# Begun sums moved from steps 15 to 21 into steps 10 to 16 of a graph kernel, constant products in steps 2 to 8, and the edge targets' load in two pieces

## The chip, the cores and the metric

The kernel runs on one core of one Trainium2 chip. The metric is the device time of one execution in microseconds (us); lower is better. The median of three runs of the kernel before is 1319.82 us (1316.94 to 1322.85). One further execution was profiled; all rows below come from it.

## The reference

Input are x (3125 nodes x 256), 53,125 edges sorted by target node (src, dst) with a type of 16 each, and small weights. Two layers follow each other, each added to x:

```
h = relu(layernorm(x))
# layer 1: attention over edges, 4 heads of 16
ZU = h @ U[k];  logit = <ZU[src], ZU[dst]> / 4
alpha = softmax of the logits over the edges of one target
agg = sum over edges of alpha * ZU[src];  back through U and Dmat, relu
x = x + that
# layer 2: relational sum and a GRU cell
h = relu(layernorm(x))
red = sum over edges of (h[src] + rel[type])
x = x + GRU(red, h)
```

## The kernel before, in words

**Windows.** The nodes are cut into 25 windows of 125. Since the edges are sorted by target, a window's edges lie in at most 18 tiles of 128 edges. All loops over windows are unrolled, so every engine has one long list of instructions in a fixed order, tied to the others by semaphores. "Step t" below is the call `attend(t)` on each engine, which handles window t of the attention layer; steps 1 to 22 use this function. In this document a step starts where VectorE subtracts the maxima from the logits (L1190).

**One step.** TensorE adds the dense part (L2216), makes the target rows of window t+1 by one-hot products (`target_rows`, L2033, 36 matmul records), sums the weighted rows of window t (`sum_rows`, L2166, 36 records), transposes rows and logits (L2174, L2181, L2040), and turns the means (`turn_means`, L2224). VectorE computes the weights V (L1195), one-hots and logits, waits for `sum_rows`, divides by the sums (`weigh`, from L1304 "den"), scans the logits of window t+1 (L1176, L1178), and ends with L1323 to L1332 and one-hot pairs. GpSimd starts 18 indirect gathers (L834, 128 rows each) for window t+3 as soon as V of window t is there; step 22 and later have none.

**Counts.** The second layer needs, for each window, the 125 x 3125 matrix of how often node s is a source for target d. It is made of 25 blocks of 125 columns. Steps 1 to 22 also compute these counts for windows 0 to 21 ("count products", `count_ahead`, L2238): seven groups 0 to 6 in a step, four matmuls each and one in the last. Each group waits for the pair one-hots that VectorE makes (L1109). ScalarE copies the groups out (`keep_staged`, L1799), and the SyncE queue (SP) stores them to DRAM (`store_counts`). TensorE's `target_rows` of the next step waits until the last group was copied. The page names the line of a helper where one records the operation.

**Begun sums.** red of a window is counts times the rows of h, which are kept as three bf16 parts ("thirds"). A block therefore costs three matmuls of 256 columns in the attention layer (`part_blocks`, L2113), or one of 512 and one of 256 in the second layer (`sum_blocks`, L2281 and L2280). To take work off the second layer, the sums of windows 0 to 20 are begun early: `begun(t)` says for how many of the 25 blocks. Windows 7 to 20 are begun two steps after their own step, straight from the staged counts (`begin_sum`): the first half between `sum_rows` and the transposes ("early blocks"), the rest after count group 4. Windows 0 to 6 are begun in steps 15 to 21, with 14 blocks each, from counts that are loaded back (`begin_sum_again`, `load_again`, the dictionary AGAIN). In those steps all 14 early blocks of the window two behind come before the transposes. All use the same half of PSUM bank 5, so each waits until ScalarE has copied the one before (`keep_part`), and SP stores it (`store_part`).

**SP's order.** In `prefetch(t)`: load the edge targets of window t+2 (`load_window`, L605, one broadcast load to 125 partitions) and its halo, load counts back, store counts, store parts, store own products, store h2. Behind that, in t = 2 to 5, `load_rows` loads edge rows of groups 2 and 3 (L525), which TensorE turns behind steps 4 and 6 (`turn_rows_of_edges`, L1964) and ScalarE copies (L1596) ahead of its next `exponentials` (L1637).

**Second layer.** `gru(t)` on each engine, for 25 windows. TensorE finishes the sum of window t+1 from block `begun(t+1)` on and computes the gates of window t between them. Windows 22 to 24 have nothing counted ahead.

## Time and profile before

| | |
|---|---|
| median of 3 runs | 1319.82 us |
| the profiled execution | 1316.35 us |
| its span, first to last instruction | 1314.5 us |
| mean granted TensorE clock | 0.77 of 2.4 GHz |
| TensorE matmul busy | 900.6 us (69% of the span) |
| VectorE busy | 635.1 us (48%) |
| ScalarE busy | 417.6 us (32%) |
| GpSimd busy | 473.8 us (36%) |
| moved by DMA | 119.17 MB, mean 91 GB/s |

The share of busy time is a mean over stages. The span falls into a setup of some 129 us, steps 0 to 24 of the attention layer up to about 1100 us, and the second layer. Times in rows are counted from the first instruction. "Idle before" in square brackets is how long the engine stood still ahead of the row, and what ended it; "issue" means that the profile shows nothing it waited for, "remote" that the releaser is unknown to it.

### The profile page before, as it was taken

How to read it: one execution, taken by the hardware profiler on the slowest of the kernel's cores; microseconds unless marked ns; L12 is line 12 of the kernel's file. 1: busy time of each engine (PE TensorE's matmuls, PEld its weight loads, DVE VectorE, ACT ScalarE, POOL GpSimd, SP SyncE). 2: the span in 40 equal slices, each digit the busy share in tenths (PEclk: the TensorE clock that was granted, in tenths of full speed). 3: DMA queues.
4: the chain of work that ended last, by engine and by line, in shares of the span. 5: the costliest groups of instructions: out<-in, count | busy, mean ns of one | idle time of the engine just before them, and what ended most of it. 6: DMA issues, size and time to landing. Idle time of an engine off the chain costs nothing.

```text
span 1314.5 us, 14623 instructions
## 1 busy us (share of the span) xinstructions
PE 900.6 (69%) x5101; PEld 701.9 (53%) x5101; DVE 635.1 (48%) x1329; ACT 417.6 (32%) x811; POOL 473.8 (36%) x525
## 2 busy tenths in 40 slices
PE   7611676654758665577655577558755989999996
PEld 6511554433646543465544476457645856666664
DVE  5402266544446653446633454345434673555773
ACT  6301044333334332334332333234223442111132
POOL 4774544444554333553334532353245000111100
PEclk9855567766576666768866788779767989999999
DMA  7434213222242332332323232133213224545510
GB/s 162 92 70 99 57 28 86 91 71 84 71 113 69 86 89 60 100 81 75 90 64 105 62 108 87 51 107 108 81 54 111 87 85 125 178 145 160 157 59 18
DMA packets 59392, 119.17 MB, mean 91 GB/s; under 512 B 16593, under 2 KB 36751, under 8 KB 56189
## 3 DMA queue, kind: packets, MB, share of 16 engines
q1 hardware_dynamic: 39810, 93.29, 22.6%
q0 software_dynamic: 18448, 24.82, 10.0%
q8 instruction: 43, 0.70, 0.2%
q10 hardware_dynamic: 1056, 0.07, 0.1%
q14 instruction: 35, 0.29, 0.1%
HBM read 81.34 MB, written 36.68 MB: 90 GB/s over the span
## 4 chain that ended last, share of the span: by engine, by line
PE 42%; DVE 19%; issue 17%; another core or an unknown queue 16%; ACT 3%; DMA 1%; SPq 1%; DVEq 0%; POOL 0%; ACTq 0%
PE bank L2113 10%; PE bank L2033 6%; DVE setup L1109 6%; PE bank L2166 6%; PE bank L2281 5%; PE bank L2311 3%; PE bank L2280 2%; DVE zus L1109 2%; PE bank L2312 1%; DVE oh L1097 1%; PE bank L2216 1%; DVE runs L1178 1%; PE bank L1936 1%; DVE L L1153 1%
## 5 line engine op out<-in xcount | busy, mean ns | idle before, releaser
L834 POOL DMA_INDIRECT shared<-zu_table,src_col x306 | 291.3, 952 | 371.5 <-DVE layer L1195 280.0
L834 POOL DMA_INDIRECT zs_third<-zu_table,src_col x144 | 136.8, 950 | 171.6 <-DVE layer L1195 129.8
L2166 PE MATMUL bank<-layer,oh 128*125 128x84 f32 x900 | 133.2, 304 | 70.6 <-issue 69.6
L1304 DVE TENSOR_SCALAR den<-bank 125x4 f32<-125x4 f32 x25 | 4.0, 161 | 349.0 <-remote 330.6
L2166 PEld LDWEIGHTS bank<-layer,oh 128*125 128x125 f32 x900 | 126.5, 221 | 69.6 <-issue 69.3
L2033 PEld LDWEIGHTS bank<-zus,shared 125*128 125x128 f32 x900 | 126.1, 227 | 15.3 <-issue 14.6
L2033 PE MATMUL bank<-zus,shared 125*128 125x64 f32 x900 | 127.9, 312 | 6.1 <-ACT setup L1799 3.4
L1109 DVE TENSOR_TENSOR setup<-iota_b,bank 128x500 bf16<-128x500 bf16 (+1 forms) x224 | 124.4, 609 | 2.3 <-PE bank L2238 2.1
L1717 ACT ACTIVATE turned<-bank 128x500 f32<-128x500 f32 x22 | 12.9, 587 | 326.3 <-PE bank L2181 213.4
L2238 PE MATMUL bank<-setup 128*125 128x125 bf16 x400 | 51.7, 253 | 81.7 <-issue 62.8
L1742 ACT ACTIVATE shared<-shared,node_id 125x2304 f32<-125x2304 int32 x25 | 55.4, 2216 | 141.8 <-remote 87.4
L2113 PE MATMUL bank<-wide,cnt_rows 125*125 125x256 bf16 x300 | 60.7, 347 | 55.8 <-issue 55.8
L2238 PEld LDWEIGHTS bank<-setup 128*125 128x125 bf16 x400 | 43.1, 163 | 104.5 <-issue 76.3
L2113 PEld LDWEIGHTS bank<-wide,cnt_rows 125*125 125x125 bf16 x300 | 47.6, 178 | 68.8 <-issue 68.7
L2113 PE MATMUL bank<-wide,setup 125*125 125x256 bf16 x225 | 44.0, 341 | 46.1 <-issue 46.1
L1799 ACT ACTIVATE setup<-bank 125x500 bf16<-125x500 f32 (+1 forms) x91 | 56.9, 679 | 45.6 <-PE bank L2238 44.8
L1150 DVE TENSOR_TENSOR layer<-shared,bank 128x512 f32<-128x512 f32 (+1 forms) x51 | 28.0, 549 | 86.8 <-remote 73.0
L2198 PE MATMUL bank<-whhT,turned 128*125 128x512 f32 x100 | 66.2, 749 | 0.0
L2113 PEld LDWEIGHTS bank<-wide,setup 125*125 125x125 bf16 x225 | 35.4, 175 | 56.8 <-issue 56.8
L1097 DVE SCALAR_TENSOR_TENSOR oh<-iota_w,win_first,bank 128x2250 f32<-128x2250 f32 x24 | 61.2, 2551 | 8.0 <-ACT bank L1753 8.0
L855 POOL DMA_DIRECT2D shared<-counts_table x22 | 11.7, 535 | 146.9 <-PE bank L2281 87.0
L1744 ACT ACTIVATE shared<-shared,ones 125x2304 f32<-125x2304 f32 x25 | 55.4, 2215 | 0.8
(253 smaller groups left out, 1736.3 us busy)
## 6 DMA issues: line engine op xcount, KB each, us to landing
shared<-in_edges SPq DMA_DIRECT2D x25, 1125.0 KB
own_table<-own_out SPq DMA_DIRECT2D x25, 375.0 KB
counts_table<-setup SPq DMA_DIRECT2D x13, 683.6 KB
shared<-own_table SPq DMA_DIRECT2D x14, 448.0 KB
counts_table<-cnt_rows SPq DMA_DIRECT2D x9, 683.6 KB
shared<-zu_table,src_col POOLq DMA_INDIRECT x306
zs_third<-own_table SPq DMA_DIRECT2D x7, 448.0 KB
h_table<-h2s SPq DMA_DIRECT2D x25, 125.0 KB
```

Source lines behind the costliest of these rows:

```text
L834: nc.gpsimd.indirect_dma_start(out=zs[t % 3][:, j * KR:(j + 1) * KR], out_offset=None, in_=zu_table, in_offset=bass.IndirectOffsetOnAxis(a ...
L1097: nc.vector.scalar_tensor_tensor(o, in0, win_first[:, bass.ds(t, 1)], col, ALU.add, ALU.is_equal).then_inc(oh_made, 1)
L1109: nc.vector.tensor_tensor(chunk(t, n, key)[:, 0:(b - a) * W].rearrange("p (g w) -> p g w", w=W), io, ps(3, 128, at + a, at + b).unsqueeze( ...
L1742: nc.scalar.activation(away, dst_bc[h], ACT.Abs, bias=node_id[0:W, t:t + 1], scale=-1.0).then_inc(away_made, 1)
L1744: nc.scalar.activation(ohT, away, ACT.Relu, bias=ones[0:W, :], scale=-1.0).then_inc(oht_made, 1)
L1799: nc.scalar.activation(staged_in(t).rearrange("p (a g d) -> p g a d", a=NW, g=BW)[:, a:b, :, :], ps(g % 2, W, 0, (b - a) * W).rearrange("p ...
L2033: last = mm(ps(c, 128, (j - a) * KR, (j - a + 1) * KR), ohT[:, j * 128:(j + 1) * 128], zus[0:W, t, :], start=True, stop=True)
L2113: last = mm(ps(5, W, 0, D), counts[:, a * W:(a + 1) * W], thirds(a)[:, m, :], start=a == 0 and m == 0, stop=a == begun(t) - 1 and m == 2)
L2166: last = mm(edge_sums(t), oh[:, h, j * W:(j + 1) * W], V[:, j, :], start=j == 0, stop=j == C - 1)
L2198: mm(ps(7, W, 0, 2 * D), rows, whhT[:, c, 0:2 * D], start=False, stop=c == CH - 1)
L2238: last = mm(ps(g % 2, W, k * W, (k + 1) * W), chunk(t, n, 0)[:, k * W:(k + 1) * W], chunk(t, n, 1)[:, k * W:(k + 1) * W], start=True, stop ...
L2281: last = mm(ps(bank, W, 0, 2 * D), rows, v[:, 0:2, :].rearrange("p m d -> p (m d)"), start=a == begun(t), stop=a == NW - 1)
```

## The change

The sums of windows 0 to 6 are begun in steps 10 to 16, one step for each, and with 9, 10, 10, 9, 8, 7 and 7 blocks (windows 1, 0, 2, 3, 4, 5, 6) where each had 14. They get the other half of bank 5. In those steps the reloaded blocks stand between count group 5 and count group 6; the second half of the sum two behind stays ahead of group 5. In the other steps this second half moves behind group 5. The early blocks of windows 7 to 18 are now `begun(t) // 2` (4, 4, 5, 5, 6, 6, 7 and so on) where they were 7, and 14 from window 13 to 18. A new function `keep_clock` puts 21 matmuls of a constant, whose results nobody reads, between groups 5 and 6 in steps 2 to 8 and 22. `load_window` loads partitions 0 to 111 and 112 to 124 with two DMAs. `load_rows` moves from the end of `prefetch(t)` to behind the window load of `prefetch(t + 1)`.

```
-        AGAIN = {15 + n: t for n, t in enumerate((1, 2, 3, 4, 5, 6, 0))}
+        AGAIN = {10: (1, 0, 9), 11: (0, 0, 10), 12: (2, 0, 10), 13: (3, 0, 9), 14: (4, 0, 8), 15: (5, 0, 7), 16: (6, 0, 7)}
+        BUSY = {**{t: 7 for t in range(2, 9)}, 22: 7}
+        RELOADED = [t for t, lo, hi in AGAIN.values() if lo == 0]
...
         def begun(t):
-            return 0 if t not in PARTS else min(t + 1, MOST) if t >= FOLLOW else MOST
+            return 0 if t not in PARTS else min(t + 1, MOST) if t >= FOLLOW else max(hi for n, lo, hi in AGAIN.values() if n == t)
 
         def early_blocks(t):
-            return MOST if t + 2 in AGAIN or t >= SINGLE else MOST // 2
+            return MOST if t >= SINGLE else begun(t) // 2
...
+        def part_sums(t):
+            return ps(5, W, D, 2 * D) if t in RELOADED else ps(5, W, 0, D)
...
             def load_window(t, h):
...
-                sp.dma_start(dst_bc[h], bass.AP(edges.tensor, one.offset, [[0, W], [1, SPAN]])).then_inc(l_bc[h], 16)
+                for lo, hi in SIXTEENTHS:
+                    sp.dma_start(dst_bc[h][lo:hi, :], bass.AP(edges.tensor, one.offset, [[0, hi - lo], [1, SPAN]])
+                                 ).then_inc(l_bc[h], 16)
...
             def prefetch(t, h):
                 load_window_behind(t, h)
-                if t in AGAIN:
-                    load_again(t)
+                for g in (2, 3):
+                    a, b = GROUPS[g]
+                    middle = (a + b) // 2
+                    if t == 2 * g - 1:
+                        load_rows(sp, g, a, middle)
+                    if t == 2 * g:
+                        load_rows(sp, g, middle, b)
+                if t in AGAIN and AGAIN[t][1] == 0:
+                    load_again(AGAIN[t][0])
...
-                begin_sum(t - 2, early_blocks(t - 2), MOST)
+                if t in AGAIN:
+                    begin_sum(t - 2, early_blocks(t - 2), MOST)
+                if counts:
+                    count_ahead(t - 1, 5)
                 if t in AGAIN:
                     begin_sum_again(t)
+                else:
+                    begin_sum(t - 2, early_blocks(t - 2), MOST)
+                    if t in BUSY:
+                        keep_clock(BUSY[t])
                 if counts:
-                    count_ahead(t - 1, 5)
                     count_ahead(t - 1, 6)
+
+            def keep_clock(blocks):
+
+                for n in range(3 * blocks):
+                    mm(ps(2, W, D, D + 2 * W).rearrange("p (a w) -> p a w", a=2), iota_b[:, :],
+                       iota_b[:, :].unsqueeze(1).broadcast_to([128, 2, W]), start=True, stop=True)
```

## Rows read from the trace of the kernel before

**Rows 1.** The page's second part: granted TensorE clock in 40 slices, tenths.

```profile
PEclk9855567766576666768866788779767989999999
```

**Rows 2.** Who waited for whom, whole span: total us, times, longest us.

```profile
DVE den L1304 <- remote: 330.6, 21, 21.0
...
PE bank L2113 <- issue: 101.9, 99, 2.5
```

**Rows 3.** Windows by stage: steps 2 to 8, 9 to 14, 15 to 21.

```profile
core 0: us, PE busy (x) PEld busy (x) DVE busy (x) ACT busy (x) POOL busy (x), PEclk, DMA share, GB/s
214.12:484.21 270.09, 167.10 (x871) 127.24 (x869) 138.84 (x283) 96.19 (x181) 119.37 (x126) 0.67 0.30 84
484.21:727.30 243.09, 157.21 (x925) 124.02 (x923) 118.82 (x242) 83.40 (x155) 102.26 (x108) 0.73 0.33 83
727.30:1034.80 307.50, 208.57 (x1424) 179.04 (x1423) 138.94 (x281) 99.96 (x189) 119.33 (x126) 0.79 0.28 85
```

**Rows 4.** Windows from the first gather to "den", steps 3, 5, 12, 16.

```profile
254.12:279.96 25.84, 11.52 (x85) 9.82 (x83) 8.25 (x13) 7.10 (x10) 17.05 (x18) 0.72 0.29 90
332.18:357.95 25.77, 17.75 (x84) 16.77 (x84) 8.30 (x14) 7.04 (x10) 17.04 (x18) 0.50 0.27 76
607.82:633.62 25.80, 11.77 (x81) 9.71 (x81) 8.21 (x13) 7.33 (x11) 17.06 (x18) 0.67 0.47 117
772.69:798.60 25.91, 11.82 (x84) 10.74 (x83) 8.43 (x14) 8.91 (x16) 17.06 (x18) 0.72 0.36 110
```

**Rows 5.** Windows from "den" to the turned means, steps 12 and 16.

```profile
633.62:637.72 4.10, 4.10 (x27) 4.00 (x25) 1.29 (x6) 0.86 (x2) 0.00 (x0) 0.55 0.16 65
...
798.60:805.28 6.68, 6.68 (x56) 6.68 (x54) 1.27 (x6) 0.53 (x2) 0.00 (x0) 0.81 0.01 1
```

**Rows 6.** Timeline of step 12: start us, us, engine line op, idle before.

```profile
607.28 4.20 PE L2033 MATMUL bank<-zus,shared 125*128 125x64 f32 x36 [0.27 <-ACT setup L1799]
...
607.82 1.01 POOL L834 DMA_INDIRECT shared<-zu_table,src_col  x1 [18.71 <-DVE layer L1195]
...
633.62 0.16 DVE L1304 TENSOR_SCALAR den<-bank 125x4 f32<-125x4 f32 x1 [17.12 <-remote]
...
637.44 0.68 DVE L1176 TENSOR_TENSOR_SCAN runs<-cutf,bank 72x256 f32<-72x256 f32 x1 [2.74 <-PE bank L2040]
...
643.63 1.47 PE L2113 MATMUL bank<-wide,setup 125*125 125x256 bf16 x12
...
646.10 0.66 PE L2238 MATMUL bank<-setup 128*125 128x125 bf16 x5 [1.00 <-DVE setup L1109]
```

**Rows 7.** Timeline of TensorE in step 16.

```profile
773.93 4.20 PE L2033 MATMUL bank<-zus,shared 125*128 125x64 f32 x36
777.97 2.80 PE L2166 MATMUL bank<-layer,oh 128*125 128x84 f32 x24
...
811.21 4.75 PE L2113 MATMUL bank<-wide,spare 125*125 125x256 bf16 x42
```

**Rows 8.** Timeline at the end of step 4.

```profile
327.71 0.66 PE L2238 MATMUL bank<-setup 128*125 128x125 bf16 x5 [1.60 <-DVE setup L1109]
...
328.76 0.76 PE L1964 MATMUL bank<-ident,cnt_rows 54*128 54x54 f32 x9 [0.39 <-DVE cnt_rows L1213]
...
330.28 0.23 ACT L1637 ACTIVATE bank<-dif 128x72 f32<-128x72 f32 x1
```

**Rows 9.** Timeline at the end of step 7.

```profile
444.82 1.65 DVE L1109 TENSOR_TENSOR setup<-iota_b,bank 128x500 bf16<-128x500 bf16 x4 [1.58 <-PE bank L2238]
```

**Rows 10.** Timeline of TensorE at the end of step 22.

```profile
1060.34 0.76 PE L2238 MATMUL bank<-zus 128*125 128x125 bf16 x5 [2.31 <-DVE zus L1109]
1060.89 2.02 PE L2216 MATMUL bank<-VV,turned 128*125 128x256 f32 x4
```

**Rows 11.** Windows in the second layer: sums of 11 blocks (four windows), of 16.

```profile
1115.19:1142.45 27.26, 27.26 (x134) 17.99 (x133) 15.59 (x36) 4.96 (x12) 4.21 (x8) 1.00 0.62 189
1151.21:1159.64 8.43, 8.43 (x44) 5.72 (x43) 3.99 (x10) 1.31 (x3) 1.05 (x2) 1.00 0.50 147
```

**Rows 12.** Timeline of SP's DMA issues in step 3.

```profile
271.26 13.38 SPq L525 DMA_DIRECT2D cnt_rows<-in_edges  x5
285.88 0.33 SPq L605 DMA_DIRECT2D shared<-in_edges  x1
```

More of the change, by code:

```diff
@@ L263, in begun, with last_parts, parts_before @@
         def begun(t):
-            return 0 if t not in PARTS else min(t + 1, MOST) if t >= FOLLOW else MOST
+            return 0 if t not in PARTS else min(t + 1, MOST) if t >= FOLLOW else max(hi for n, lo, hi in AGAIN.values() if n == t)
         def early_blocks(t):
-            return MOST if t + 2 in AGAIN or t >= SINGLE else MOST // 2
+            return MOST if t >= SINGLE else begun(t) // 2
         def middle_part(t):
-            return t - 2 if t - 2 in PARTS[FOLLOW:] and early_blocks(t - 2) == MOST else None
-        def last_part(t):
-            return AGAIN[t] if t in AGAIN else t - 2 if t - 2 in PARTS[FOLLOW:] and middle_part(t) is None else None
-        PART_ORDER = [p for t in range(NW) for p in (middle_part(t), last_part(t)) if p is not None]
+            return t - 2 if t - 2 in PARTS[FOLLOW:] and t - 2 >= SINGLE else None
+        def last_parts(t):
+            follows = [t - 2] if t - 2 in PARTS[FOLLOW:FOLLOW + SINGLE - FOLLOW] else []
+            reloaded = [AGAIN[t][0]] if t in AGAIN and AGAIN[t][2] == begun(AGAIN[t][0]) else []
+            return follows + reloaded
+        PART_ORDER = [p for t in range(NW) for p in [middle_part(t)] + last_parts(t) if p is not None]
+        assert sorted(PART_ORDER) == list(PARTS)
         def nth_part(t):
             return PART_ORDER.index(t) + 1
+        def part_sums(t):
+            return ps(5, W, D, 2 * D) if t in RELOADED else ps(5, W, 0, D)
+        def parts_before(t):
+            same = [p for p in PART_ORDER[:nth_part(t) - 1] if (p in RELOADED) == (t in RELOADED)]
+            return nth_part(same[-1]) if same else 0
         def part_out(t):
@@ L631, in prefetch @@
                 load_window_behind(t, h)
[L632 to L633 removed]
+                for g in (2, 3):
[7 more added lines that the diff above has]
+                    load_again(AGAIN[t][0])
                 if t <= AHEAD + 1:
                     store_counts(t - 2)
[L636 to L637 removed]
+                for n in last_parts(t - 1):
+                    store_part(n)
                 store_own(t - 2)
@@ L641, in prefetch, with load_again @@
                     store_part(middle_part(t))
-            def load_again(step):
-                t = AGAIN[step]
-                if step - 1 in AGAIN:
-                    sp.wait_ge(part_made, nth_part(AGAIN[step - 1]))
+            def load_again(t):
+                n = RELOADED.index(t)
+                if n:
+                    sp.wait_ge(part_made, nth_part(RELOADED[n - 1]))
                 for lo, hi in SIXTEENTHS:
@@ L1693, in attend @@
                 cuts(t + 1, 1 - h)
-                if last_part(t - 1) is not None:
-                    keep_part(last_part(t - 1))
+                for n in last_parts(t - 1):
+                    keep_part(n)
                 if t >= 2:
@@ L2112, in part_blocks @@
                     for m in range(3):
-                        last = mm(ps(5, W, 0, D), counts[:, a * W:(a + 1) * W], thirds(a)[:, m, :],
+                        last = mm(part_sums(t), counts[:, a * W:(a + 1) * W], thirds(a)[:, m, :],
                                   start=a == 0 and m == 0, stop=a == begun(t) - 1 and m == 2)
```

27 lines of the change are left out of this document (10 added, 17 removed).

## The prediction

> **What bounds the kernel now.** I read the clock slices first [rows 1], then the waits of the whole span [rows 2]. The longest is VectorE's "den", 330.6 us in 21 waits. It should wait only for `sum_rows`. The timeline of step 12 shows when it runs [rows 6]: `sum_rows` follows L2033, so it is done by about 616.5, yet "den" starts at 633.62. Here the reader is to see a distance that does not move: from the first of 18 gathers to "den" are 25.84, 25.77, 25.80 and 25.91 us in steps 3, 5, 12 and 16 [rows 4], at a granted clock of 0.50 as at 0.72. **A second number is as fixed: TensorE starts 81 to 85 matmuls in that stretch, whatever they are.** At 0.11 us each they are some 9 us of work, so for the rest TensorE crawls; that is its 101.9 us of idle "issue" at the begun sums alone [rows 2], and the 24 of 36 `sum_rows` matmuls that step 16 gets through before the others trickle [rows 7]. I take it as a quota of about 83 matmuls beside the gathers. What exceeds it is done behind "den".
>
> A step therefore costs: last step's V to "den", 25.8 us, fixed by the gathers; then the matmuls left over; then the scan and VectorE's busy chain to the next step's start. Step 12 has 27 matmuls left in 4.10 us, step 16 has 56 in 6.68 us [rows 5]. By stage a step is 270.09/7 = 38.6 us, 243.09/6 = 40.5 us and 307.50/7 = 43.9 us [rows 3]. Of the last difference, 3.4 us for about 29 matmuls, one matmul more is 0.115 us. That is also what one costs at full clock (4.75 us for 42 [rows 7]), so I use it for changes in both directions. The second layer is bound by TensorE: the busy column equals the window [rows 11].
>
> **Removed from the attention layer, added to the second.** Begun blocks of windows 0 to 6 fall from 98 to 60. A second layer period with 16 blocks takes 8.43 us, with 11 blocks 27.26/4 = 6.815 us [rows 11], so a block is 0.323 us. Windows 1 to 6 get 34 more: 11.0 us. The four of window 0 come in steps 23 and 24, which have gaps; nothing if those cover them, 1.3 us if not; I take nothing. A little of the first two periods was idle; I give 0.8 us back. Sum **+10.2**, between +9.5 and +12.3.
>
> **Steps 9 to 21.** Here I count how many matmuls lie between the first gather and the turned means, before and after. L2033 starts 0.54 us before the first gather in step 12 [rows 6], 1.24 us behind it in step 16 [rows 7, 4]. Now count group 5 starts 2.4 us ahead of the next gather (it waits for its pairs until 646.10, and the gather of step 13 stands as far behind it as that of step 12 behind its own). Four products, 0.45 us; then the reloaded blocks, 0.33 us each; then group 6 and four dense products, 1.2 us. So L2033 starts 1.55 us behind the gather after 7 blocks, 1.9 after 8, 2.2 after 9, 2.55 after 10. Against step 12's start this puts 13, 16, 19 and 22 matmuls more into the quota. Early blocks take out three each. By step:
> - 9: +13 (constants of step 8) and -9 (4 blocks for 7) = +4. 10: the four late blocks of step 9 now behind group 5, +6, and -9 = -3.
> - 11: +19 - 6 = +13. 12: +22 - 6 = +16. 13: +22 - 3 = +19. 14: +19 - 3 = +16.
> - 15: +15 - 21 = -6. 16 to 20: start as in step 16 before, so 0 - 21 each = -105. Step 21 is as before.
>
> Up 65 matmuls, +7.5 us; down 111 and 3, -13.1 us. Step 22 has no gathers and starts L2033 0.54 + 1.24 = 1.8 us earlier, since step 21 has no 42 matmuls ahead: -1.8. Sum **-7** (rounded), between -20 and +2: the lower end if the quota is none (rival below), the upper if matmuls left over run wholly at half clock. The blocks that stay ahead of group 5 cost nothing: 12 of them end at 645.10 and TensorE then idles 1.00 us [rows 6], which holds seven blocks just so. Without that gap seven would cost 2.3 us.
>
> **Constants in steps 2 to 8.** 21 matmuls of 250 columns, by the nearest row 4.75/42 = 0.113 us each, 2.3 us, behind group 5. Steps 3 to 8 then look like step 16 up to `sum_rows`: 36 + 36 + 8 fill the quota, and the four row and three logit transposes come behind "den" at 0.21 us (half clock). The scan needs them within 1 us of "den": 0.5 us late, six times, +3.3. In steps 4 and 6 something else is queued behind them: the turning of edge rows, whose copies stand ahead of ScalarE's exponentials and so of V and the first gather. It starts at 328.76 [rows 8]; group 5 starts at 327.71, so the constants end at 330.45 and the exponentials move from 330.28 to 332.0: +1.75, twice. In return step 7, where half clock held VectorE's pairs for 1.58 us [rows 9], should lose that: -1.7. Sum **+5**, between -3 and +9.
>
> **Constants in step 22.** The gap of 2.31 us ahead of group 5 stays, and the dense products behind it run at half clock now (2.02 us for four [rows 10]). The constants add 1.5 us if the clock rises quickly, 3.4 if not, less what a higher clock gives back in step 23: **+2**, between 0 and +3.4.
>
> **Loads.** The window load is issued at 285.88 behind the row loads of 13.38 us [rows 12]; it now comes first and, in two pieces, lands sooner. Nobody on the path waits for it, as "den" is fixed by the gathers. `store_counts` now waits behind `load_again`, which waits for the reloaded blocks some 3 us into the step; its buffers are needed 25 us later. One DMA issue more is 0.4 us on a queue with slack. 0 for all, between -1 and +1; without the gathers' cover the wait for the targets would come to ScalarE.
>
> **Sum:** 10.2 - 7 + 5 + 2 = +10.2, so 1326.6 us against the profiled execution's 1316.35 (span 1314.5 and 1.85 around it). The median of the runs lies 3.5 us above that execution; on it the forecast is **1330 us**.
>
> **The rivals.**
> - *No quota in matmuls, only in time* (0.11). Then steps 15 to 20 fall to 40.5 us, 6 x 3.4 = -20.4, and 36 early matmuls fewer in steps 9 to 14 give -4.1, with no charge for late starts. With step 22's -1.8 this makes 10.2 - 26.2 + 5 + 2 = -9: 1311 us, faster. For it: no row shows what makes the idle "issue", so it need not go by a count. Against: four equal counts [rows 4]. It decides in step 11: the means would be turned within 4.3 us of "den". The Trainium skill, Runtime: NRT & Kernel Launch, section Instruction fetch mechanics, says that instructions are fetched ahead in blocks and that this is mostly hidden; by it no quota should arise from fetching, and only this rival's time would hold. The trace's 101.9 us of "issue" do not agree, whatever makes them.
> - *The constants hold the clock* (0.05). Step 12 runs 3.7 of its 4.10 us behind "den" at half clock (that makes the 0.55 granted [rows 5]); were steps 9 to 21 at full there, 13 x 1.8 = -24: 1306 us. It decides on whether TensorE is busy beside the gathers, where it starves, so I give it little. The Trainium skill, TensorE: Matmul & The Clock Gate, section What's actually happening, says that activity releases the throttle, which speaks for constants; they fill the end of a step, where the clock is up in all but a few steps.
> - *The clock falls in the gap ahead of group 5* (0.14). In steps 17 to 21 nothing fills it now, as in step 22 [rows 10]. Five times 21 or so matmuls at half clock, 1.6 us each beyond the sum: +8, 1338 us.
> - *Constants cost nothing* (0.12), if the transposes fit the quota and the rows turn in a shadow: 1322 us, no change.
>
> The forecast itself has 0.58, with its own range 1324 to 1337. A measurement tells some 0.5% from no change here, 6.6 us. Faster 0.16 (the first two rivals); same 0.2 (the last rival and 0.08 of the forecast, its lower edge); slower 0.64. The range 1313 to 1340 leaves both -24 and half of -9 out.
>
> **What would show it.** Four rows of the changed trace: 81 to 85 matmuls and 25.8 us from first gather to "den" also in steps 11 to 14, with `sum_rows` unfinished there; means turned about 5.7 us behind "den" in steps 12 to 14 and 5 us in 16 to 20; ScalarE's exponentials 1.7 us later behind steps 4 and 6; periods of windows 1 to 6 longer by 0.323 us a block. The forecast is wrong if the count in step 12 is near 100, or if steps 15 to 20 fall under 41 us.

## The result, and the profile after

The changed kernel is slower: 1346.46 us (1341.37 to 1352.00, ten runs) against 1322.16 us (1316.94 to 1334.02) of the kernel before, ratio 1.018 with the interval 1.015 to 1.0209. The forecast was 1330 us in 1313 to 1340, which is +10.2 us for a measured +24.3: right in sign, 14 us short in size. The runs came in six sessions, each with the kernel before beside it, and the size turned out to depend on the session: 1349.11 us in the second (ratio 1.0197, 1.0145 to 1.0248), 1325.79 us in the sixth (1.0072, 1.0042 to 1.0103). So both profiles are shown. Disturbed executions are left out of the ratios: one of 1363 us, which is the first profile of the changed kernel, and two of the ten of one kernel of the third session. "The changed kernel" below is its profile of the second session (span 1347.6), "the sixth session" that of the last (span 1322.5).

The granted clock in 40 slices, answering [rows 1], the changed kernel:

```profile
PEclk9855556775677776678876888677867789999999
```

Its waits (us in total, times, longest), answering [rows 2]. The wait of "den" for what the profile cannot name has halved (330.6 before), and that of ScalarE's one-hots of the targets (L1756) took its place; the idle "issue" has moved from the begun sums (101.9 us before) to `sum_rows` (69.6 us before):

```profile
ACT shared L1756 <- remote: 239.1, 17, 21.3
...
PE bank L2194 <- issue: 191.8, 174, 3.2
...
DVE den L1318 <- remote: 168.0, 11, 21.0
```

Windows of the changed kernel: steps 2 to 8, 9 to 14, 15 to 21 (answering [rows 3]), then 22 and 23:

```profile
216.20:493.77 277.57, 169.03 (x997) 129.89 (x997) 139.89 (x284) 96.90 (x181) 119.38 (x126) 0.71 0.31 81
493.77:747.26 253.49, 164.05 (x1060) 140.20 (x1058) 120.23 (x241) 85.27 (x159) 102.22 (x108) 0.76 0.33 88
747.26:1047.69 300.43, 193.71 (x1218) 167.75 (x1215) 140.30 (x282) 99.56 (x186) 119.32 (x126) 0.76 0.30 82
1047.69:1079.67 31.98, 29.09 (x167) 25.87 (x165) 19.84 (x41) 13.91 (x26) 0.00 (x0) 0.73 0.20 61
1079.67:1102.77 23.10, 21.24 (x131) 17.25 (x130) 13.59 (x30) 8.92 (x24) 2.22 (x4) 0.86 0.34 101
```

The same two last windows, steps 22 and 23, of the kernel before:

```profile
1034.81:1060.59 25.78, 22.93 (x187) 19.92 (x185) 19.82 (x41) 14.30 (x27) 0.00 (x0) 1.00 0.30 100
1060.59:1081.47 20.88, 18.05 (x103) 13.95 (x101) 13.50 (x31) 8.87 (x24) 2.21 (x4) 0.84 0.32 98
```

And the same five windows of the changed kernel in the sixth session:

```profile
211.82:484.97 273.15, 162.36 (x997) 126.48 (x995) 139.25 (x284) 96.95 (x181) 119.39 (x126) 0.73 0.32 83
484.97:729.61 244.64, 158.87 (x1060) 136.13 (x1058) 119.53 (x242) 85.19 (x159) 102.26 (x108) 0.78 0.34 92
729.61:1024.51 294.90, 191.38 (x1218) 165.66 (x1215) 139.66 (x282) 99.60 (x186) 119.32 (x126) 0.76 0.31 83
1024.51:1056.75 32.24, 29.23 (x168) 26.13 (x166) 19.82 (x41) 13.93 (x26) 0.00 (x0) 0.74 0.20 60
1056.75:1079.29 22.54, 19.76 (x131) 16.44 (x129) 13.59 (x31) 8.81 (x24) 2.21 (x4) 0.92 0.35 105
```

The whole account, in us against the profiled execution of before (steps from the starts of L1190, the second layer from the first start of L2301, and of the same lines after):

| stage | before | changed | difference | sixth session | forecast |
|---|---|---|---|---|---|
| setup | 128.8 | 128.0 | -0.8 | -3.8 | 0 |
| steps 0, 1 | 85.3 | 88.2 | +2.9 | +1.5 | 0 |
| steps 2 to 8 | 270.1 | 277.6 | +7.5 | +3.1 | +5 |
| steps 9 to 14 | 243.1 | 253.5 | +10.4 | +1.6 | +7.5 |
| steps 15 to 21 | 307.5 | 300.4 | -7.1 | -12.6 | -12.8 |
| steps 22, 23 | 46.7 | 55.1 | +8.4 | +8.1 | +0.2 |
| step 24, up to the second layer | 19.0 | 19.0 | 0 | 0 | 0 |
| second layer | 214.1 | 225.9 | +11.8 | +10.1 | +10.2 |
| sum | 1314.5 | 1347.6 | +33.1 | +8.0 | +10.1 |

The profiled execution of before lies 5.8 us under the median of its ten runs (1316.35 against 1322.16), so the +33.1 are +24 to +27 between medians. Two things stand out. Steps 22 and 23 lose 8 us in every session, where the sum had nothing. And the sixth session's total of +8.0 lies near the sum's +10.1 only because these 8 us meet others that it did not lose: it agrees in steps 15 to 21 and in the second layer, but lost 6 us less in steps 9 to 14, and its setup was 3.8 us shorter, as setups go (124.4 to 129.2 us over all profiles).

The second layer went by the price of a block. The first row is the first period, in which the sum of window 1 is finished, with 9 begun blocks for 14; it took 7.22 us before. The second is a period where seven blocks are begun for 14, answering [rows 11]. 9.09 - 6.82 = 2.27 us for seven is 0.324 us each, as forecast (0.323):

```profile
1121.77:1130.61 8.84, 8.51 (x44) 5.72 (x43) 2.04 (x5) 3.06 (x5) 1.06 (x2) 1.00 0.37 114
...
1165.03:1174.12 9.09, 9.09 (x49) 6.21 (x48) 4.00 (x10) 1.31 (x3) 1.06 (x2) 1.00 0.50 145
```

### The profile page after: what moved, and what is told of

Same layout as the page of the kernel before. It is cut to its first block, busy times and chain, and to the rows that moved or that the text cites. A ratio compares the mean times of both kernels' runs of the same rounds, so it can differ in the third digit from the quotient of the medians.

```text
span 1361.3 us, 14932 instructions
## 1 busy us (share of the span) xinstructions
PE 928.6 (68%) x5231; PEld 740.6 (54%) x5231; DVE 640.3 (47%) x1329; ACT 419.6 (31%) x811; POOL 473.4 (35%) x525
## 4 chain that ended last, share of the span: by engine, by line
PE 51%; issue 17%; DVE 14%; another core or an unknown queue 14%; ACT 2%; DMA 1%; DVEq 0%; SPq 0%; ACTq 0%
PE bank L2194 9%; PE bank L2141 7%; PE bank L2047 6%; PE bank L2309 5%; DVE setup L1123 4%; PE bank L2339 3%; PE bank L2308 3%; PE bank L2226 2%; DVE zus L1123 2%; PE bank L2113 2%; PE bank L2266 2%; PE bank L2340 1%; PE bank L1950 1%; PE bank L2244 1%
## 5 line engine op out<-in xcount | busy, mean ns | idle before, releaser
L2194 PE MATMUL bank<-layer,oh 128*125 128x84 f32 x900 | 161.4, 311 | 210.1 <-issue 209.1
L2194 PEld LDWEIGHTS bank<-layer,oh 128*125 128x125 f32 x900 | 146.1, 230 | 218.1 <-issue 217.6
L1756 ACT ACTIVATE shared<-shared,node_id 125x2304 f32<-125x2304 int32 x25 | 55.4, 2216 | 293.3 <-remote 271.3
L2047 PEld LDWEIGHTS bank<-zus,shared 125*128 125x128 f32 x900 | 116.3, 210 | 7.4 <-issue 6.0
L2047 PE MATMUL bank<-zus,shared 125*128 125x64 f32 x900 | 115.6, 292 | 5.0 <-issue 2.9
L2266 PEld LDWEIGHTS bank<-setup 128*125 128x125 bf16 x400 | 45.9, 178 | 68.6 <-issue 44.2
L2226 PE MATMUL bank<-whhT,turned 128*125 128x512 f32 x100 | 71.3, 802 | 0.0
L869 POOL DMA_DIRECT2D shared<-counts_table x22 | 11.7, 535 | 160.4 <-PE bank L2309 90.9
L2141 PE MATMUL bank<-wide,cnt_rows 125*125 125x256 bf16 x300 | 51.6, 347 | 6.7 <-issue 6.7
L2339 PE MATMUL bank<-wihT,layer 128*125 128x512 f32 x100 | 53.6, 618 | 0.0
L1813 ACT ACTIVATE cnt_rows<-bank 125x500 bf16<-125x500 f32 (+1 forms) x63 | 41.4, 685 | 37.6 <-PE bank L2266 36.4
```

The lines of the kernel that those rows point to most:

```text
L1756: nc.scalar.activation(away, dst_bc[h], ACT.Abs, bias=node_id[0:W, t:t + 1], scale=-1.0).then_inc(away_made, 1)
L1813: nc.scalar.activation(staged_in(t).rearrange("p (a g d) -> p g a d", a=NW, g=BW)[:, a:b, :, :], ps(g % 2, W, 0, (b - a) * W).rearrange("p ...
L2047: last = mm(ps(c, 128, (j - a) * KR, (j - a + 1) * KR), ohT[:, j * 128:(j + 1) * 128], zus[0:W, t, :], start=True, stop=True)
L2141: last = mm(part_sums(t), counts[:, a * W:(a + 1) * W], thirds(a)[:, m, :], start=a == 0 and m == 0, stop=a == begun(t) - 1 and m == 2)
L2194: last = mm(edge_sums(t), oh[:, h, j * W:(j + 1) * W], V[:, j, :], start=j == 0, stop=j == C - 1)
L2226: mm(ps(7, W, 0, 2 * D), rows, whhT[:, c, 0:2 * D], start=False, stop=c == CH - 1)
```

## The experiments

Kernels of one session are compared with each other and by their ratio to before; across sessions I rely on single steps of the traces.

### Second session: the parts, and the gathers

The changed kernel once more, unchanged.

> The changed kernel once more, for a second profile: the one at hand took 1363 us while the ten timed runs lie at 1341 to 1352. If the profile at hand shows the change as it mostly runs, steps 2 to 8 are again some 42 us each (294 us in all, 23 more than before) and TensorE's constants run at half clock in steps 3, 4, 6 and 7. If that was a matter of this one execution, steps 2 to 8 take some 280 us here and the whole some 1346 us. In both cases the quota holds: 81 to 91 matmuls between first gather and den, and at least 28.0 us from the step's start to den.

Measured: 1349.11 us, ratio 1.0197.

Without constants:

```diff
-        BUSY = {**{t: 7 for t in range(2, 9)}, 22: 7}
+        BUSY = {}
```

> The changed kernel without the unread products. It tells which part holds the 14 us that the sum missed. Theory A, the constants (they run at half clock, stand ahead of the turned edge rows, and push the targets' handover behind den): 1346 less some 15, 1331 us. Theory B, the moved sums (clock falling in the empty 2.3 us ahead of count group 5 in steps 17 to 22, sums unfinished at den in steps 11 to 14): only the forecast 5 to 7 us go, 1340 us.

Measured: 1344.52 us, ratio 1.0163 (1.0114 to 1.0212), above both theories: the moved sums held the larger part, and more than theory B gave them. Steps 2 to 8 are back at 270.2 us, but step 23 takes 29.8 for 23.1: the constants of step 22 earn what the others cost.

The constants alone, on the kernel before, between groups 5 and 6 in steps 2 to 8 and 22:

```diff
+                if t in BUSY:
+                    keep_clock(BUSY[t])
                 if counts:
                     count_ahead(t - 1, 6)
```

> The kernel before with the 21 unread products between count groups 5 and 6 in steps 2 to 8 and 22, and nothing else. Theory A: +15 us or more, 1337 us, with the first gather 4 us later in steps 5 and 7 and den past 28.5 us in steps 4 and 8. Theory B: +5 to +7 us, 1328 us. The theory that constants hold the clock: at or below the kernel before, no half clock at the start of steps 5 and 7.

Measured: 1338.63 us, ratio 1.0123 (1.0063 to 1.0183). Steps 2 to 8 take 280.1 us, +10.0. Parts do not add here: +17 alone (8 to 24 by the interval), 5 when taken out of the whole.

The gathers of a step held back until the last step's sums are done:

```diff
                     pool.wait_ge(V_made, t - 2 + CREDIT)
+                    pool.wait_ge(agg_made, t - 2)
```

> The kernel before with one wait more on GpSimd: the 18 gathers for window t+3 start when the sum products of window t are done, not when V is. It tests what fixes den. If den waits because the gathers hold back TensorE's handovers, den comes at once behind the sums, about 10 to 12 us into the step, and the quota of some 83 matmuls then covers the transposes, means and counts of this step and the target rows of the next; the step is the gathers' 25.9 us plus the sums' 4 us, some 31 us for 40, and the kernel 150 us faster, about 1170 us. If den waits for something else that only ends then, steps get longer by the 8 us by which the gathers start later: 20 times 8, about 1480 us. If nothing but the gathers' own time counts and the rest follows behind as now: 1320 to 1480 us.

Measured: 1354.67 us, ratio 1.0244 (1.0171 to 1.0316), inside the third expectation and slower than before. "den" now comes as soon as `sum_rows` is done, 0.7 us ahead of the first gather, where it stood 25.8 us behind it. The rest waits instead. In step 3, ScalarE and VectorE stand idle beside the gathers, although the count products that ScalarE copies had ended at 270.0:

```profile
262.19 0.16 DVE L1305 TENSOR_SCALAR den<-bank 125x4 f32<-125x4 f32 x1 [4.13 <-PE bank L2167]
262.90 1.18 POOL L835 DMA_INDIRECT shared<-zu_table,src_col  x1 [21.12 <-PE bank L2167]
...
275.70 0.75 ACT L1800 ACTIVATE setup<-bank 125x500 bf16<-125x500 f32 x1 [7.64 <-remote]
275.70 1.26 DVE L1110 TENSOR_TENSOR setup<-iota_b,bank 128x500 bf16<-128x500 bf16 x2 [4.58 <-remote]
```

From the first gather's start to the last one's end are 22.2 to 24.3 us, as before (22.2), but TensorE starts 42 to 84 matmuls in that time, where it was 69 to 79. So in some steps the stretch was as long with half of a quota of 83 used: handovers between engines are held back beside the gathers too, and moving the gathers gains nothing.

### Third session: order and load

The kernel before with fewer begun blocks in the old places:

```diff
-            return 0 if t not in PARTS else min(t + 1, MOST) if t >= FOLLOW else MOST
+            return 0 if t not in PARTS else min(t + 1, MOST) if t >= FOLLOW else (10, 9, 10, 9, 8, 7, 7)[t]
...
-                part_blocks(t, again, 0, MOST)
+                part_blocks(t, again, 0, begun(t))
```

> The kernel before with the begun blocks of windows 0 to 6 cut from 98 to the 60 of the change, left where they were (steps 15 to 21, ahead of count group 5). Theory 1, the sum of the prediction: the second layer is 10.2 to 11.8 us longer, and the 38 blocks less save little in steps 15 to 21, since the pairs of group 5 come no earlier and TensorE idles instead: +9 to +12 us. Theory 2, a block costs the attention layer what it costs the second layer (0.33 us of TensorE): steps 15 to 21 fall by up to 38 x 0.345 = 13 us and the whole is within 3 us of before.

Measured: 1327.59 us, ratio 1.0053 (1.0028 to 1.0078). Between the theories in the total: the second layer takes 225.8 us (+11.7), steps 15 to 21 take 297.7 (-9.8). The 38 blocks cost 0.26 us each there, so neither "nothing is saved" nor "0.345 each". These two lines leave +1.9; the larger part of the loss is step 23, 28.7 us for 20.9:

```profile
1048.37:1077.05 28.68, 26.91 (x110) 21.27 (x109) 13.63 (x31) 8.89 (x24) 2.22 (x4) 0.58 0.29 81
```

Nothing of the change's order is in this kernel, and TensorE idles the same 2.31 us ahead of group 5 of step 22 as before [rows 10]. Yet the granted clock stands at 0.50 for 23.9 us behind it, where before it did for 3.4 us. No run shows what makes the difference. With the same blocks in the change's order (no constants) the ratio is 1.0163, and 1.0106 in the sixth session: the reordering as such costs about as much again, and in the sixth session step 22 takes 33.4 us for 24.5 here.

The changed kernel without constants, the second halves ahead of group 5 in every step:

```diff
-                if t in AGAIN:
-                    begin_sum(t - 2, early_blocks(t - 2), MOST)
+                begin_sum(t - 2, early_blocks(t - 2), MOST)
                 if counts:
                     count_ahead(t - 1, 5)
```

> The changed kernel without the constants and with the second halves of the following sums ahead of count group 5 in every step, so that the gap of 2.3 us ahead of group 5 is filled in steps 17 to 22. Against the changed kernel without constants (1344.5 us). Theory 1, the clock falls in that gap: the count products, dense products and sum_rows behind it run at full clock, 1.6 us a step in steps 17 to 21 and some 5 us in step 22, so 8 to 13 us less, 1332 to 1336 us, with a granted clock near 1.0 from 2 us behind the gap. Theory 2, the gap costs nothing of its own, since the gathers bound the steps: 1343 to 1346 us.

Measured: 1325.65 us over all ten runs, 1322.4 without the two disturbed ones, ratio 0.9998 (0.9957 to 1.0039). In steps 18 to 21 the target rows start 1.6 to 2.2 us into the step for 4.7 to 5.0, and steps 15 to 21 take 288.5 us, where the kernel without constants takes 301.9, and 296.4 in the sixth session: some 8 us or more belong to the place of the second halves, clock and order together.

The changed kernel with constants in step 22 alone:

```diff
+        BUSY = {22: 7}
```

> The changed kernel with constants in step 22 alone. Theory 1, terms add: the constants of steps 2 to 8 cost 7.5 us (277.6 against 270.1) and those of step 22 save 6.7 us in step 23: 1338 us. Theory 2, the constants of steps 2 to 8 also pay for themselves in steps 9 to 14: then it takes what the changed kernel takes less 3 us or so, 1344 to 1347 us.

Measured: 1333.06 us, ratio 1.0089 (1.0058 to 1.012), 5 us under theory 1 and further under theory 2. I read this as the terms adding, then; with what the sixth session showed of sessions, the run alone does not bear it.

The loads alone, on the kernel before (the diff of `load_window` and the moved `load_rows` of the change):

```diff
+                for lo, hi in SIXTEENTHS:
+                    sp.dma_start(dst_bc[h][lo:hi, :], bass.AP(edges.tensor, one.offset, [[0, hi - lo], [1, SPAN]])
+                                 ).then_inc(l_bc[h], 16)
...
-                act.wait_ge(l_bc[h], 16 * (i + 1))
+                act.wait_ge(l_bc[h], 32 * (i + 1))
```

> The kernel before with the load of the edge targets in two pieces and the row loads moved one step on, behind the window loads; nothing else of the change. Theory 1, as the prediction has it: 0, between -1 and +1 us, since den is bound to the gathers. Theory 2, the 2.9 us that steps 0 and 1 took longer in the changed kernel, and ScalarE's late one-hots (13 to 28 us into a step for 8), come from these loads: +3 us or more, with the one-hots late here too.

Measured: 1321.82 us, ratio 0.9998 (0.9966 to 1.0029); one-hots at 8 us into the steps as before. The loads cost nothing, as the sum had it.

### Fourth session: the gap ahead of group 5

First, what the gap is. TensorE of the changed kernel at the end of steps 17 and 21, the first behind 2.31 us of idleness with second halves behind group 5, the second ahead of step 22:

```profile
870.90 0.44 PE L2266 MATMUL bank<-zus 128*125 128x125 bf16 x4 [0.42 <-DVE zus L1123]
873.66 0.44 PE L2266 MATMUL bank<-zus 128*125 128x125 bf16 x4 [2.31 <-DVE zus L1123]
873.94 3.95 PE L2141 MATMUL bank<-wide,cnt_rows 125*125 125x256 bf16 x21
...
1047.44 0.66 PE L2266 MATMUL bank<-zus 128*125 128x125 bf16 x5 [2.31 <-DVE zus L1123]
...
1049.30 7.91 PE L2047 MATMUL bank<-zus,shared 125*128 125x64 f32 x36 [0.15 <-ACT cnt_rows L1813]
1057.00 7.80 PE L2194 MATMUL bank<-layer,oh 128*125 128x84 f32 x36
```

The 21 matmuls behind the gap take 3.95 us where 21 take 2.4 at full clock, and the target rows and `sum_rows` of step 22 take 7.91 and 7.80 us for the 4.2 and 4.1 they take at full clock. The same gap filled with 21 constants in steps 17 to 21, the rest of the order left alone:

```diff
+        BUSY = {t: 7 for t in range(17, 22)}
...
+                if t in BUSY:
+                    keep_clock(BUSY[t])
                 if counts:
                     count_ahead(t - 1, 5)
```

> The changed kernel without its constants (1344.5 us), with 21 constant products in the gap ahead of count group 5 in the loop's steps 17 to 21; the second halves of the sums stay behind group 5. It keeps the clock up but leaves the order as the change made it. Theory 1, the clock is what the gap costs: most of the 19 us that moving the second halves into the gap gave comes here too, 1328 to 1334 us. Theory 2, the order costs it: 21 products between group 5 and the target rows of the next step start those rows late behind the first gather, so they count against the 82 matmuls: the clock alone gives 3 to 8 us, 1337 to 1342 us, and target rows still start over 3 us into the step.

Measured: 1328.35 us, ratio 1.0044 (1.0017 to 1.0072), with step 22 at 24.1 us. Target rows still start 3.3 us into steps 18 to 21, for 1.6 with the second halves ahead and 4.7 to 5.0 with the gap open: of a lateness of 3.3 us, half is the clock's and half the order's. In time the clock's half bought nothing that shows in steps 17 to 20: steps 15 to 21 take 295.7 us here, and 296.2 and 296.3 in the two profiles below where the gap of step 21 alone is filled. The total fits theory 1 against 1344.5 us, but that was another session's price. What shows is step 22.

Second halves ahead, window 0 with 4 begun blocks, constants of step 22 in its gap:

```diff
-        AGAIN = {10: (1, 0, 9), 11: (0, 0, 10), 12: (2, 0, 10), 13: (3, 0, 9), 14: (4, 0, 8), 15: (5, 0, 7), 16: (6, 0, 7)}
+        AGAIN = {10: (1, 0, 9), 11: (0, 0, 4), 12: (2, 0, 10), 13: (3, 0, 9), 14: (4, 0, 8), 15: (5, 0, 7), 16: (6, 0, 7)}
+        BUSY = {22: 7}
```

> The changed kernel with the second halves ahead of group 5 in every step, no constants in steps 2 to 8, the constants of step 22 moved ahead of its group 5 (into the idle 2.31 us), and window 0's begun blocks cut from 10 to 4, so that its other blocks stand in the gaps of steps 23 and 24. Against 1325.7 us for the second halves ahead alone: the clock no longer falls at the end of step 22, so steps 22 and 23 take 25 and 21 us for 33.0 and 28.1, and six reloaded blocks less in step 11 give 2 us: 1308 to 1314 us, faster than both kernels. Rival: the clock falls later anyway, in the thinly filled step 23: 1318 to 1324 us.

Measured: 1322.66 us, ratio 1.0012 (0.9988 to 1.0035), no faster than with the second halves ahead alone: a miss. Step 23 came to 19.8 us, but step 22 stayed at 33.0. I had taken the gap at the end of step 22 for the one that slows step 22; it is the gap at the end of step 21, empty even here, because the sum of window 19 is done in one piece early in that step.

All begun sums ahead of group 5:

```diff
+                begin_sum(t - 2, early_blocks(t - 2), MOST)
                 if t in AGAIN:
-                    begin_sum(t - 2, early_blocks(t - 2), MOST)
+                    begin_sum_again(t)
                 if counts:
                     count_ahead(t - 1, 5)
```

> The changed kernel without constants, with the second halves and the reloaded blocks all ahead of count group 5. Against 1325.7 us (second halves ahead, reloaded blocks behind group 5). Theory 1, the quota: steps 11 to 16 no longer start their target rows 3.3 to 4.3 us late, den is back at 27.9 to 28.0 us there and the late scans come 2 us sooner, against up to 2 us a step by which group 5 comes later: within 4 us of 1325.7. Theory 2, what stands ahead of group 5 beyond the 2.3 us of its gap delays the next V and gather one for one, seven times 2 to 3 us: 1338 to 1345 us.

Measured: 1330.52 us, ratio 1.0049 (1.0018 to 1.008). Outside theory 1 (8 us above the undisturbed 1322.4) and further from theory 2: what stands ahead of group 5 beyond its gap is no cheaper than what stands behind it. No gain.

The constants of the change on the kernel before, but ahead of group 5:

```diff
+                if t in BUSY:
+                    keep_clock(BUSY[t])
                 if counts:
                     count_ahead(t - 1, 5)
                     count_ahead(t - 1, 6)
```

> The kernel before with the same 21 constant products in steps 2 to 8 and 22, but ahead of group 5, in the idle time that is there for its pairs. Behind group 5 they cost 17 us. Theory 1, what costs is their place (late target rows, late transposes, late edge rows), not their work: 0 here, 1318 to 1324 us, or less if steps 5 and 7 (granted clock 0.56, 0.53) speed up. Theory 2, the gap is too short or the products themselves cost: 1328 to 1338 us.

Measured: 1319.64 us, ratio 0.9984 (0.9965 to 1.0003): nothing, where the same matmuls one count group later cost 17 in the second session. Their place is the cost.

### Fifth session: the whole account

Second halves ahead, window 0 with 4 blocks, and both last gaps filled:

```diff
+        BUSY = {21: 7, 22: 7}
```

> The same as the kernel with the second halves ahead and window 0 at 4 blocks (1322.7 us), with 21 constants also in the gap ahead of group 5 of the loop's step 21, which its sum leaves empty since it is done whole before the turned means. There the clock fell for 20.48 us and step 22 took 33.0 us for 24.5 at full clock. Theory 1, that gap alone set step 22: step 22 at 24 to 25 us, the whole at 1312 to 1317 us, faster than both kernels. Theory 2, the clock falls somewhere else in step 22: 1319 to 1324 us.

Measured: **1297.83 us, ratio 0.9856 (0.9822 to 0.9889)**, faster than both kernels, and by more than expected. Of the 24.8 us under the kernel with the gap of step 21 open, step 22 (24.1 us for 33.0) explains 9; steps 2 to 8 and 9 to 14, the same work in both, took 4.5 and 8.4 us less.

The changed kernel without constants, the gap of step 21 alone filled:

```diff
+        BUSY = {21: 7}
```

> The changed kernel without its constants (1344.5 us), with 21 constants ahead of group 5 in the loop's step 21 alone. Theory 1: step 22 falls from 32.2 to 24 to 25 us and nothing else moves, 1335 to 1338 us. Then the +6.2 us of step 22 that the sum lacked come from this one gap. Theory 2, what the steps before did decides the clock: step 22 stays above 30 us and the time at 1342 to 1346 us.

Measured: 1321.49 us, ratio 1.0022 (1.0003 to 1.0041). That is 23 us under the kernel without constants, of which step 22 (24.1 us for 32.2) explains 8. Steps 9 to 14, the same work in both, took 243.9 us for 248.4. Something other than the kernel differed.

### Sixth session: four kernels on one chip

No edits; the same four kernels once more.

> The changed kernel once more, beside the three below on one chip. 1343 to 1351 us, ratio 1.017 to 1.020, if what it loses does not depend on the chip.

> The changed kernel without constants, once more. Theory 1, the gap of step 21 alone is worth 8 us (step 22 at 24.1 for 32.2 us) and the rest of the 23 us between this kernel (1344.5, ratio 1.016) and the one with that gap filled (1321.5, ratio 1.002) was another chip and its luck with the clock in steps 9 to 21, since steps 9 to 14 differed by 4.5 us though both do the same there: here it takes 1328 to 1334 us. Theory 2, it is a property of the kernel: 1343 to 1346 us again.

> The kernel with the gap of step 21 filled, once more. Theory 1: 8 us, within 2, below the changed kernel without constants on this chip. Theory 2: 20 us or more below it.

> The kernel with the second halves ahead and the gaps of steps 21 and 22 filled, once more, to see whether its 1.4% below the kernel before holds: ratio 0.982 to 0.990. If its gain too was the chip's, 0.992 to 0.998.

| kernel | median, us | ratio to before |
|---|---|---|
| changed | 1325.79 | 1.0072 (1.0042 to 1.0103) |
| without constants | 1331.69 | 1.0106 (1.0071 to 1.0141) |
| that, gap of step 21 filled | 1322.68 | 1.0030 (1.0005 to 1.0055) |
| second halves ahead, both gaps filled | 1301.59 | 0.9890 (0.9844 to 0.9935) |

Side by side the gap is worth 9.0 us (theory 1). Step 22 of the kernel with the open gap:

```profile
1024.49:1057.89 33.40, 30.67 (x168) 27.58 (x165) 19.83 (x42) 13.91 (x26) 0.00 (x0) 0.69 0.19 57
```

and with it filled, first the window, then TensorE in it. The clock stands at 1.00 and the same 72 matmuls take 4.20 and 4.11 us:

```profile
1023.01:1047.06 24.05, 21.05 (x168) 17.95 (x165) 19.74 (x42) 13.91 (x26) 0.00 (x0) 1.00 0.28 80
```

```profile
1020.29 2.42 PE L2113 MATMUL bank<-iota_b 128*125 128x250 bf16 x21
1022.76 0.66 PE L2266 MATMUL bank<-zus 128*125 128x125 bf16 x5
...
1024.62 4.20 PE L2047 MATMUL bank<-zus,shared 125*128 125x64 f32 x36 [0.27 <-ACT cnt_rows L1813]
1028.66 4.11 PE L2194 MATMUL bank<-layer,oh 128*125 128x84 f32 x36
```

The Trainium skill, TensorE: Matmul & The Clock Gate, section What's actually happening, says that the throttle is released by activity; the filled gap agrees, 9.4 us of one step for 2.4 us of unread matmuls. The open gap agrees only late: the granted clock stayed at 0.50 for 20.5 us, through target rows of 7.78 us and `sum_rows` of 7.80 us with no idle time between them. My expectation for the changed kernel (1343 to 1351 us) missed: its loss depends on the session. The last kernel keeps 1.1 to 1.4% under before in both sessions it ran in. Its steps 15 to 21, 22 and 23:

```profile
726.31:1009.87 283.56, 189.69 (x1239) 153.32 (x1236) 139.06 (x281) 99.02 (x186) 119.30 (x126) 0.78 0.33 86
1009.87:1033.92 24.05, 23.32 (x189) 20.11 (x186) 19.74 (x42) 13.91 (x26) 0.00 (x0) 1.00 0.29 88
1033.92:1055.44 21.52, 19.72 (x122) 14.83 (x120) 13.50 (x31) 8.88 (x24) 2.22 (x4) 0.92 0.42 115
```

## What a session changes

Windows from the first gather to "den" of the changed kernel, steps 3, 12, 13, 16 and 18, answering [rows 4]:

```profile
256.30:282.12 25.82, 13.34 (x88) 11.02 (x87) 8.30 (x13) 8.06 (x14) 17.05 (x18) 0.71 0.41 113
620.19:647.48 27.29, 13.75 (x92) 12.88 (x90) 8.48 (x13) 4.68 (x13) 17.06 (x18) 0.72 0.33 90
663.07:690.50 27.43, 14.04 (x92) 13.14 (x90) 8.47 (x13) 4.69 (x13) 17.03 (x18) 0.69 0.33 90
791.62:817.76 26.14, 11.69 (x83) 11.01 (x81) 8.48 (x13) 8.60 (x16) 17.04 (x18) 0.72 0.36 99
876.53:903.24 26.71, 14.23 (x86) 12.67 (x85) 8.29 (x13) 5.39 (x13) 16.99 (x18) 0.69 0.26 71
```

The same steps 3, 12, 13 and 18 in the sixth session:

```profile
251.60:277.22 25.62, 12.66 (x88) 10.81 (x87) 8.30 (x14) 8.06 (x14) 17.05 (x18) 0.70 0.45 123
608.03:634.04 26.01, 12.71 (x92) 12.13 (x90) 8.48 (x13) 8.60 (x16) 17.05 (x18) 0.74 0.36 100
649.19:675.10 25.91, 12.80 (x92) 12.19 (x90) 8.39 (x13) 8.60 (x16) 17.05 (x18) 0.73 0.36 100
855.24:882.74 27.50, 15.24 (x91) 14.10 (x90) 8.12 (x13) 4.97 (x12) 16.98 (x18) 0.69 0.25 69
```

GpSimd does its 18 gathers in 17.05 us in both. Where nothing overruns, the distance is 25.8 us in the first four sessions' profiles (25.75 to 25.99 as the mean of steps 2 to 9) and 25.6 in those of the fifth and sixth (25.59 to 25.69). For the kernel before that is 0.2 us a step; its medians moved by 3 us between the second and the sixth session (1321.8 to 1318.6; 1323.4 in the third). But the same 92 matmuls of steps 12 and 13 pass in 26.0 us there and need 27.3 here. Over steps 9 to 21 "den" was late by 11.6 us in all in the second session and by 4.0 us in the sixth. A chip is not the cause by itself: the fourth and fifth session ran on the same one, with 25.8 and with 25.6 us.

What a late `sum_rows` drags behind it shows in TensorE of the changed kernel in step 12:

```profile
645.89 1.56 PE L2194 MATMUL bank<-layer,oh 128*125 128x84 f32 x7 [1.13 <-issue]
647.24 2.87 PE L2141 MATMUL bank<-wide,setup 125*125 125x256 bf16 x15
650.99 0.43 PE L2202 MATMUL bank<-ident,hrow_own 125*128 125x125 f32 x2 [0.88 <-ACT h2s L1837]
```

and in ScalarE, where the one-hots that stood 8 us into the step before start 28 us into it:

```profile
645.98 2.21 ACT L1756 ACTIVATE shared<-shared,node_id 125x2304 f32<-125x2304 int32 x1 [21.16 <-remote]
648.23 2.21 ACT L1758 ACTIVATE shared<-shared,ones 125x2304 f32<-125x2304 f32 x1
650.35 0.58 ACT L1837 ACTIVATE h2s<-xs,rsw 125x256 f32<-125x256 f32 x1
```

The one-hots wait for the target rows' handover from TensorE. The handover is made early (target rows end 8.4 us into the step) but seen only 19.5 us later. In the kernel before, too, the one-hots start 13.6 to 17.9 us into steps 16 to 21, with the target rows done at 7.5. I take it that the gathers keep it back, as the profile names no releaser. Then h2 comes behind "den", and TensorE waits 0.88 us for it ahead of the logit transposes and so of the scan. This chain stood in no step of the prediction.

## Why the prediction was right or wrong

- **The quota of about 83 matmuls: useful as a count, not shown as a mechanism.** Counted by their starts, every profile with gathers in their old place has 74 to 95 in that stretch in steps 2 to 21 (once 99, where it grew to 30 us), and "den" stays at 25.6 to 26 us unless `sum_rows` is unfinished. As forecast, step 12 stays under 100 and steps 15 to 20 over 41 us (42.5 and 41.6 on average); means turned 4.4 to 5.6 us behind "den" in steps 12 to 14, for 5.7. But the sixth session passes 92 matmuls in 26.0 us, where the quota should have made "den" late, and steps 9 to 14 cost +1.6 us for +7.5. The first rival, no quota in matmuls, fails by its own sign, means turned within 4.3 us of "den" in step 11 (5.1 and 4.6), but not by steps 15 to 21: they fell by 7 to 13 us with the gaps open, and by 18.6 to 23.9 us in the kernels with the second halves ahead, near its 20.4. Which of the two holds stays open. I took "den" itself as immovable when `sum_rows` is what overruns; in steps 11 to 14 it came 0.8 to 1.6 us late, which the price of 0.115 us a matmul had to cover and, in the slower sessions, did not. Steps 9 to 14 are +10.4 for +7.5 there, +1.6 in the sixth.
- **The second layer: right**, +10.37 us in its first six periods for +10.2; 1.6 us more in the period of window 20 in the second session, and not in the sixth. The kernel before with fewer begun blocks shows the same 1.6 us; the cause is open.
- **Steps 15 to 21: too good by 6 us for the second session; the number of the sixth (-12.6 for -12.8) was luck.** The step that failed is "16 to 20: start as in step 16 before", with "Step 21 is as before": target rows start 3.3 us into steps 16 and 17, as said, but 4.7 to 5.0 us into steps 18 to 21 (6.2 into step 21 of the second session), in both sessions.
- **Step 22: wrong, in every session.** The term "-1.8" should have been +6.2. The earlier start is real, -1.3 us in the kernel before with fewer begun blocks (24.5 us for 25.8), but the term had no place for the clock. The third rival named this mechanism with the right place, "in steps 17 to 21 nothing fills it now", and priced it at 1.6 us a step, five times. Filling the gaps of steps 17 to 20 bought nothing that shows; the dear gap is that of step 21, after which no gathers hide the half clock, and 72 matmuls and 42 sums run at it. Measured by filling it: 9.0 us. I read [rows 10] as a cost of step 22 to itself and did not ask what the same gap does one step earlier. With 8 us for it the sum would have been 1338 us, the time of the third rival, which had 0.14. That the two times meet is chance, since the rival's 8 us were five equal gaps.
- **Constants in steps 2 to 8: right mechanism, size uncertain** (+7.5 and +3.1 for +5; alone +10.0). Single profiles without constants there took 266.9 to 273.7 us, so +3.1 by itself says little; beside the three other kernels of its session (266.9 to 268.7 us) the sixth's 273.1 is +4.5 to +6.3. The edge rows came as forecast, behind the constants, and V waited for ScalarE:

```profile
332.49 2.42 PE L2113 MATMUL bank<-iota_b 128*125 128x250 bf16 x21
...
334.90 0.77 PE L1978 MATMUL bank<-ident,cnt_rows 54*128 54x54 f32 x9
...
336.44 0.23 ACT L1651 ACTIVATE bank<-dif 128x72 f32<-128x72 f32 x1
336.70 1.36 DVE L1209 TENSOR_TENSOR layer<-zs_third,bank 128x1152 f32<-128x1152 f32 x1 [3.36 <-ACT bank L1651]
```

  Against [rows 8] the first gather behind step 4 stands 5.2 us into step 5 for 3.5, +1.7 for a forecast of +1.75, and behind step 6 it stands at 5.0 for 3.0.
- **Constants in step 22: sign wrong in effect.** +2 was forecast for their cost. They cost nothing that shows, and without them step 23 takes 28 to 30 us for 22 to 23: they earn 6 us. The prediction had nothing for what they make good: step 23 also takes 28.7 us in the kernel before with fewer begun blocks, so this loss comes without the change's order. In the sixth session the changed kernel is faster than itself without constants. The second rival (constants hold the clock, 0.05) holds in this one place.
- **Loads: right**, 0 alone. What steps 0 and 1 lost (+2.9, +1.5) is no mark of theirs: the kernel before with fewer begun blocks, which has neither loads nor constants changed, lost 4.5 us there.
- **A slip in the sum:** step 10's 3 matmuls are taken off twice, once within "up 65" and once in "down 111 and 3". It is worth 0.3 us.
- **The range** reached to 1340 and took its width from costs inside one execution. No term stood for how the same overrun is priced in another session, 20 us here.

Open: what differs between sessions, what in the gathers holds back the other engines' instructions and handovers, and why one gap of 2.31 us costs 3.4 us of half clock in one kernel and 24 in another. No run changed the gathers' number or kind. Steps 9 to 14 differ by 8 us between two kernels that do the same there on the same chip (252.2 and 243.9 us, fourth and fifth session), so single profiles do not price a term under some 5 us.

## What to carry to other kernels

Unread or early work is free only in idle time that ends by itself, and the same 21 matmuls in each of eight steps cost nothing ahead of a wait and 17 us behind it. When work is moved out of a gap, ask first what clock the work behind the gap runs at, and follow it into the next stage, where nothing may hide it. And where one stretch lets only so much pass (here some 83 matmuls beside the gathers), a kernel that fills it to the brim carries a loss that differs by session: leave slack, or widen the range by what the overrun can cost (20 us here).

## What was not expected of the hardware

- Behind one gap of 2.31 us in TensorE's work its granted clock stood at 0.50 for 17.1 us (second session) and 20.5 us (sixth, without constants), through work that is dense (7.91 us for 36 target rows, 7.80 for `sum_rows`); 21 unread matmuls of 2.42 us prevented it, worth 9.0 us.
- The same 2.31 us at the end of step 22 cost 3.4 us of half clock in the kernel before and 23.9 us in the one with fewer begun blocks, with the same work on both sides of the gap.
- The same program with the same 18 gathers of 17.05 us lets 92 matmuls of other work pass in 26.0 us in one session and in 27.3 us in another, and its median moves from 1349 to 1326 us, while that of the kernel before, with 78 to 83 matmuls there, moves from 1322 to 1319 us.
- A handover from TensorE to ScalarE, made 8.4 us into a step, was seen 19.5 us later while gathers ran. With the gathers behind `sum_rows`, ScalarE and VectorE stood idle at the counts up to 10.6 and 8.5 us, ended by what the profile calls remote.
